# State-space weights split into f16 halves ahead of time and loaded by transposing DMAs, and a later place for the attention's maximum matmuls

### What does this kernel compute?

```python
x = x + attn_a(layernorm(x))      # 128 heads, head_dim 4, rope dim 64, softmax over 256 keys
x = x + ffn(layernorm(x))
x = x + attn_b(layernorm(x))      # the state-space block
x = x + ffn(layernorm(x))

# attn_b: H=128 heads of 64 channels, G=8 groups, N=128 states, chunks of 128 tokens
proj = einsum('bsd,ed->bse', x, in_proj_w)              # in_proj_w [18560, 512]: gate, hs, B, C, dt
hBC  = silu(causal_conv4(hBC) + conv_b)
Y    = Y_diag + Y_off + hs * D                          # decays from cumsum(dt * A)
g    = Y * silu(gate)
gg   = g * rsqrt(mean over each group of 1024 channels (g*g) + eps)
out  = einsum('bsi,oi->bso', gg * norm_w, out_proj_w)   # out_proj_w [512, 8192]
```

### Which lines change?

During the attention, each pair now also loads in f32 the two `in_proj_w` tiles and the `out_proj_w` tile of the same number (and, every fourth pair, a part of the B and C tiles). GpSimd multiplies the `out_proj_w` tile by `norm_w`, ScalarE makes the high halves, VectorE the low ones, and ScalarE's DMA queue stores the halves to internal DRAM tensors. The state-space block loads them back by DMAs with `transpose=True`, straight into the f16 operands; its TensorE transposes of weights, its cuts and the norm factor are gone. The state-space block also moves one set of transposes to another PSUM bank, and loads the decay rows ahead of the out-projection tile.

In the attention, the maximum's matmuls move from units 2 to 5 to units 4 to 7, the transpose of the maximum from unit 7 to unit 1 of the next pair, and the copy of it, its move, and VectorE's cuts of the queries move along.

```diff
+        m.pair_cut = nc.dram_tensor("pair_cut", [PAIRS, 2, 2, P, D], F16, kind="Internal").ap()
+        m.bc_cut = nc.dram_tensor("bc_cut", [4 * 2 * GROUPS, 2 * P // 4, D], F16, kind="Internal").ap()
+        m.out_cut = nc.dram_tensor("out_cut", [PAIRS, 2, D, P], F16, kind="Internal").ap()
...
@@ attention, TensorE
-                        if 2 <= u < 6 and has(pr + 2):
-                            scores_for_max(pr + 2, k + 2, 2 * u - 4)
-                            scores_for_max(pr + 2, k + 2, 2 * u - 3)
+                        if u >= 4 and has(pr + 2):
+                            scores_for_max(pr + 2, k + 2, 2 * u - 8)
+                            scores_for_max(pr + 2, k + 2, 2 * u - 7)
+                        if u == 1 and has(pr + 1):
+                            turn_max(pr + 1, k + 1)
...
-                        if u == 7 and has(pr + 2):
-                            turn_max(pr + 2, k + 2)
...
@@ attention, GpSimd, once a pair
+                    nc.gpsimd.tensor_tensor(out_raw[k % 2][:, :, :], out_raw[k % 2][:, :, :],
+                                            norm_raw[k % 2][:, :].unsqueeze(1).to_broadcast([P, DC, P]), ALU.mult
+                                            ).then_inc(out_weighted, 1)
...
@@ attention, ScalarE
+                def load_weights(pr, k):
+                    act.dma_start(pair_raw[k % 2][:, :, :], w_pairs[pr] if isinstance(pr, int) else
+                                  w_pairs[ds(pr, 1)].rearrange("t p z n -> (t p) z n")).then_inc(w_landed[k % 2], 16)
+                    act.dma_start(out_raw[k % 2][:, :, :], w_out[:, :, ds(pr * P, P)]).then_inc(w_landed[k % 2], 16)
+                    act.dma_start(norm_raw[k % 2][:, :], norm_w[ds(pr * P, P)].partition_broadcast(P)
+                                  ).then_inc(w_landed[k % 2], 16)
...
+                def store_weights(pr, k):
+                    to = m.pair_cut[ds(pr, 1)].rearrange("t a s p n -> (t p) (a s) n")
+                    act.dma_start(to, pair_p[k % 2][:, :, :, :].rearrange("p a s n -> p (a s) n")
+                                  ).then_inc(cut_stored[k % 2], 16)
+                    to = m.out_cut[ds(pr, 1)].rearrange("a s (t p) i -> (a p) (s t) i", p=P)
+                    act.dma_start(to, out_p[k % 2][:, :, :, :].rearrange("p s t i -> p (s t) i")
+                                  ).then_inc(cut_stored[k % 2], 16)
...
+                def high_parts(pr, k):
+                    act.wait_ge(w_landed[k % 2], (pr - k % 2) * 24 + 48)
+                    act.wait_ge(cut_stored[k % 2], (pr - k % 2) * 16 + 1)
+                    nc.scalar.activation(pair_p[k % 2][:, :, 0, :], pair_raw[k % 2][:, :, :], ACT.Copy, scale=WS
+                                         ).then_inc(cut_hi, 1)
+                    act.wait_ge(out_weighted, pr + 1)
+                    nc.scalar.activation(out_p[k % 2][:, 0, :, :], out_raw[k % 2][:, :, :], ACT.Copy, scale=WS
+                                         ).then_inc(cut_hi, 1)
...
                 def step(pr, k):
                     for u in range(8):
+                        if u == 0:
+                            weights(pr, k)
+                        if u == 4:
+                            high_parts(pr, k)
+                            if k % 4 == 0:
+                                high_bc(pr)
                         act.wait_ge(st_ready, pr * 8 + u + 1)
...
@@ attention, VectorE, once a pair
+                    nc.vector.scalar_tensor_tensor(pair_p[k % 2][:, :, 1, :], pair_raw[k % 2][:, :, :], WS,
+                                                   pair_p[k % 2][:, :, 0, :], ALU.mult, ALU.subtract
+                                                   ).then_inc(cut_lo, 1)
+                    nc.vector.scalar_tensor_tensor(out_p[k % 2][:, 1, :, :].rearrange("p t i -> p (t i)"),
+                                                   out_raw[k % 2][:, :, :].rearrange("p t i -> p (t i)"), WS,
+                                                   out_p[k % 2][:, 0, :, :].rearrange("p t i -> p (t i)"),
+                                                   ALU.mult, ALU.subtract).then_inc(cut_lo, 1)
...
@@ state space, loads
+    def turned_pair(sp, n, k):
+        src = m.pair_cut[ds(n, 1)].rearrange("t a s p n -> (t a s p) n")
+        sp.dma_start(w_pair[k][:, :, :], src, transpose=True).then_inc(in_landed[k], 16)
...
             def load_pair(g, j, k):
-                n = g * GP + j
-                sp.wait_ge(w_lo, g * 18 + j * 2 + CREDIT)
-                load(sp, raw[k], in_landed[k], n + HS_T, n + GATE_T)
+                sp.wait_ge(half_ready, g * 36 + j * 4 + CREDIT)
+                alone(sp, m.held)
+                turned_pair(sp, g * GP + j, k)
...
+                sp.dma_start(wout_p[:, j, :, :].rearrange("p s n -> p (s n)").unsqueeze(1) if isinstance(j, int) else
+                             wout_p[:, ds(j, 1), :, :].rearrange("p j s n -> p j (s n)"),
+                             m.out_cut[ds(n, 1)].rearrange("a s n i -> (a s n) i"), transpose=True
+                             ).then_inc(wout_landed[k], 16)
...
-                load_out(g, j, k)
                 n = g * GP + j
                 sp.wait_ge(skip_added, n * 2 - 2 + CREDIT)
+                alone(sp, m.held)
                 sp.wait_ge(off_scaled, n - 1 + CREDIT)
                 load_rows(n, k)
+                load_out(g, j, k)
...
@@ state space, TensorE, ScalarE and VectorE: turn, turn_out, cut, cut_out and their calls are gone
-                    turn(src, 0, tile + 2)
-                turn_out(g, j, k)
...
-                    cut(0, tile + 2)
-                cut_out(g, j)
...
-                    cut(1, tile + 3)
```

More of the change, by code:

```diff
@@ L23 @@
 GROUPS = 8
+B_TILE = 2 * PAIRS
 GP = PAIRS // GROUPS
@@ L556, in attention @@
         ot = [sb2(f"out_t{k}", [P, 512]) for k in range(2)]
+        pair_raw = [sb2(f"pair_raw{k}", [P, 2, D]) for k in range(2)]
+        out_raw = [sb2(f"out_raw{k}", [P, DC, P]) for k in range(2)]
+        norm_raw = [sb2(f"norm_raw{k}", [P, P]) for k in range(2)]
+        bc_raw = sb2("bc_raw", [P, D])
+        pair_p = [sb2(f"pair_parts{k}", [P, 2, 2, D], F16) for k in range(2)]
+        out_p = [sb2(f"out_parts{k}", [P, 2, DC, P], F16) for k in range(2)]
+        bc_p = sb2("bc_parts", [P, 2, D], F16)
+        w_in = d["L0_attn_b_in_proj_w"]
+        w_pairs = w_in[0:2 * PAIRS * P, :].rearrange("(z t p) n -> t p z n", z=2, p=P)
+        w_bc = w_in[B_TILE * P:(B_TILE + 2 * GROUPS) * P, :].rearrange("(q r) n -> q r n", r=P // 4)
+        w_out = d["L0_attn_b_out_proj_w"].rearrange("(t p) i -> p t i", p=P)
+        norm_w = d["L0_attn_b_norm_w"]
+        out_weighted, cut_hi, cut_lo, bc_hi, bc_lo = (
+            sem("cut_" + n) for n in ("out_weighted", "hi", "lo", "bc_hi", "bc_lo"))
+        w_landed = [sem(f"cut_w_landed{k}") for k in range(2)]
+        cut_stored = [sem(f"cut_stored{k}") for k in range(2)]
+        bc_landed, bc_stored = sem("cut_bc_landed"), sem("cut_bc_stored")
         (rope_hi, rope_split, proj_done, q_hi, q_lo, s_ready, max_done, neg_turned, neg_out, st_ready, exp_done,
@@ L640, in step @@
                         load_rope(pr + 5, k + 5)
+                    if has(pr + 1):
+                        move_max(pr + 1, k + 1)
                     if has(pr - 1):
@@ new lines, in store_bc @@
+                def store_bc(pr):
+                    act.dma_start(m.bc_cut[ds(pr, 4)].rearrange("q r n -> (q r) n").rearrange("(s p) n -> p s n", p=P),
+                                  bc_p[:, :, :]).then_inc(bc_stored, 16)
+                def high_parts(pr, k):
[6 more added lines that the diff above has]
+                                         ).then_inc(cut_hi, 1)
@@ new lines, in high_bc, with weights @@
+                def high_bc(pr):
+                    act.wait_ge(bc_landed, pr * 4 + 16)
+                    after(act, bc_stored, pr * 4)
+                    nc.scalar.activation(bc_p[:, 0, :], bc_raw[:, :], ACT.Copy, scale=WS).then_inc(bc_hi, 4)
+                def weights(pr, k):
+                    if has(pr - 1):
+                        act.wait_ge(cut_lo, pr * 2)
+                        store_weights(pr - 1, k + 1)
+                        if k % 4 == 1:
+                            act.wait_ge(bc_lo, pr + 3)
+                            store_bc(pr - 1)
+                            if has(pr + 3):
+                                load_bc(pr + 3)
+                    if has(pr + 1):
+                        load_weights(pr + 1, k + 1)
@@ L806, in step @@
                                              ACT.Exp, scale=EXP_SCALE).then_inc(exp_done, 1)
-                        if u == 0 and has(pr + 1):
-                            take_max(pr + 1, k + 1)
                         if u == 1 and has(pr + 4):
                             cut_rope(pr + 4, k + 4)
+                        if u == 2 and has(pr + 1):
+                            take_max(pr + 1, k + 1)
                         if u == 2 and has(pr - 1):
@@ L816, in step @@
```

(108 more changed lines are left out.)

75 lines of the change are left out of this document (25 added, 50 removed).

### What does the profiler show before the change?

How to read it: one execution, slowest core, us unless ns; L and a number is a source line. 1 busy time by engine, 2 the same in 40 slices (tenths; PEclk the granted TensorE clock), 3 DMA queues, 4 the chain that set the end, 5 groups by cost and what they waited for, 6 DMA issues and landing times. The chain is left out here.

```text
span 2885.1 us, 52411 instructions
## 1 busy us (share of the span) xinstructions
PE 2522.9 (87%) x15612; PEld 1332.9 (46%) x15612; DVE 1939.3 (67%) x3297; ACT 1328.3 (46%) x2068; POOL 934.8 (32%) x888
## 2 busy tenths in 40 slices
PE   6899999999999682788998989989999999989867
PEld 3344444444444231455555555555555555555543
DVE  4444555445554243698798797897896996987964
ACT  3344444544444401455355454454553653553521
POOL 1000000000000010275374473572671771762741
PEclk8899999999999886899999999999999999999978
DMA  3433333333333213233132132132231230331301
GB/s 117 126 93 91 87 90 86 90 93 87 90 86 87 68 41 22 81 117 121 33 116 91 53 112 74 62 113 65 91 113 36 103 124 17 116 114 40 110 19 44
DMA packets 205042, 239.39 MB, mean 83 GB/s; under 512 B 64512, under 2 KB 132608, under 8 KB 196800
## 3 DMA queue, kind: packets, MB, share of 16 engines
q1 hardware_dynamic: 204992, 238.77, 28.8%
HBM read 174.73 MB, written 12.85 MB: 65 GB/s over the span
## 5 line engine op out<-in xcount | busy, mean ns | idle before, releaser
L805 ACT ACTIVATE probs<-bank 128x512 f32<-128x512 f32 x512 | 304.8, 597 | 449.7 <-PE bank L730 448.0
L849 DVE TENSOR_REDUCE neg_max<-bank 128x2 f32<-128x512 f32 x512 | 329.2, 685 | 238.0 <-PE bank L711 237.5
L1141 PE MATMUL bank<-xT_hi,w_in_h 128*128 128x512 f16 x1152 | 448.0, 389 | 27.2 <-DVE conv L1442 27.1
L1141 PE MATMUL bank<-xT_lo,w_in_h 128*128 128x512 f16 x1152 | 446.8, 388 | 0.0
L1141 PE MATMUL bank<-xT_hi,w_in_l 128*128 128x512 f16 x1152 | 444.2, 386 | 0.0
L1442 DVE SCALAR_TENSOR_TENSOR conv<-bank,chan,conv 128x510 f32<-128x510 f32 (+2 forms) x480 | 351.2, 744 | 55.6 <-ACT conv L1307 27.0
L1468 DVE TENSOR_SCALAR acum_slot<-acum_slot,steps_slot 128x128 f32<-128x128 f32 x1024 | 368.1, 434 | 0.0
L1616 POOL TENSOR_TENSOR g_t<-acum_slot,cb_diag 128x512 f32<-128x512 f32 x256 | 330.3, 1311 | 12.6 <-PE bank L1181 10.9
L676 POOL COPY vals_slot<-vals 128x80 f32 (+1 forms) x64 | 16.1, 253 | 883.7 <-PE bank L741 883.7
L711 PE MATMUL bank<-key_m,q_b 89*128 89x256 f16 x1024 | 160.0, 278 | 71.2 <-DMA q_a<-q_l 68.3
L1181 PE MATMUL bank<-g_t,xdt 128*64 128x128 f32 x2048 | 142.6, 282 | 86.7 <-POOL g_t L1616 86.6
(11 more groups left out here) (212 smaller groups left out, 4387.4 us busy)
## 6 DMA issues: line engine op xcount, KB each, us to landing
acum_slot<-acum_rows SPq DMA_DIRECT2D x64, 1024.0 KB, 4.9
in_raw<-_L_attn_b_in_proj_w_dram SPq DMA_DIRECT2D x128, 256.0 KB, 4.5
rope_raw<-in_L_attn_a_Wq_rope_dram SPq DMA_DIRECT2D x64, 256.0 KB, 2.8
q_b<-q_h SPq DMA_DIRECT2D x128, 128.0 KB, 2.3
q_a<-q_h SPq DMA_DIRECT2D x128, 128.0 KB, 2.3
q_a<-q_l SPq DMA_DIRECT2D x128, 128.0 KB, 2.4
out_raw<-L_attn_b_out_proj_w_dram SPq DMA_DIRECT2D x64, 256.0 KB, 4.9
grow_slot<-grow_rows SPq DMA_DIRECT2D x128, 128.0 KB, 5.1
```

What stands on the lines that cost most here:

```text
L805: nc.scalar.activation(probs[u][:, :, :].rearrange("p e q -> p (e q)"), st_bank[u % 2][:, :], ACT.Exp, scale=EXP_SCALE).then_inc(exp_done, 1)
L849: nc.vector.tensor_reduce(neg_max[k % 2][:, e * 8 + 2 * b:e * 8 + 2 * b + 2], s_bank[n % 2][:, :] .rearrange("p (t k) -> p t k", t=2), AX. ...
L1141: last = nc.tensor.matmul(b_proj[h][:, :], x, w, start=i == 0, stop=i == len(passes) - 1)
```

### How long did it take before?

| | |
|---|---|
| time, median of 3 (lowest to highest) | 2887.07 us (2886.87 to 2889.95) |
| the profiled execution | 2886.9 us, its span 2885.1 us |
| TensorE / VectorE / ScalarE / GpSimd busy over the span | 87% / 67% / 46% / 32% |
| DMA packets | 205042, 239.39 MB, mean 83 GB/s |

### Faster or slower?

Slower: a run takes 12.1% more time than it did.

| | before | after |
|---|---|---|
| time, median of 4 | 2887.32 us (2886.87 to 2889.95) | 3242.11 us (3214.69 to 3252.65) |
| the profiled execution / its span | 2886.9 / 2885.1 us | 3241.83 / 3239.9 us |
| TensorE / VectorE / ScalarE / GpSimd busy | 87 / 67 / 46 / 32% | 80 / 60 / 40 / 31% |
| first to last exponential of the attention | 116.3 to 994.7 us | 125.3 to 1401.3 us |
| state-space block, start of the first `in_proj` matmul (a B tile's) to start of the last output matmul | 1174.6 to 2840.0 us | 1568.7 to 3195.5 us |

The changed kernel is slower: ratio 1.1212, 95% interval 1.1143 to 1.1281. The attention grew by 398 us (878 to 1276). The state-space block shrank by 38 us (1665 to 1627) and the stretch between the two by 13 us (180 to 167), so what lies behind the attention gained 52 us.

A forecast was written before the change was run, and what follows sets the result against it. VectorE was taken to bound the state-space loop and TensorE the attention. From 2887 us, 115 came off for state-space cuts and 30 for the query-row wait, giving 2742 us, range 2670 to 2850.

The forecast's parts named there:

- The queues get nearly full, so of 66 us I count 30.: Attention: DMA use per 14 us pair grows from 4.9 us to 11.4 (bytes) or 14.7 (packets), so only 30 us gained.
- The strongest rival: Attention becomes DMA-bound at 17 us a pair through costly 256-byte stores, losing 192 us: 2964 us; chance of slower 0.08.
- The cuts are off the path, since VectorE and ScalarE are under half busy.: Attention: TensorE rules (814 of 900 us busy), so some 2 us of added cuts per pair cost no time.
- The later maximum removes the 66 us wait.: Attention: moving the maximum later removes TensorE's 66.1 us wait for the query rows; 30 us of it counted.
- VectorE sets the pace in the state space, so 2.1 us of cuts a pair are worth 115 us.: State-space loop: VectorE busy 17.48 of 18 us a step; removing three cuts per pair saves 134 us, counted as 115.
- GpSimd's weights come earlier: State-space loop: GpSimd's weights, for which TensorE idled 86.6 us, depend on VectorE's differences and come 2.1 us earlier per pair.
- The transposing loads fit.: State-space block: transposing loads of 768 KB a pair take an estimated 3 us; even several times slower than plain loads they fit.

### Why was the prediction wrong?

Forecast were 2742 us, 145 us faster; measured were 3242 us, 355 us slower, outside the range. The main cause: the weights' stores and loads were issued from ScalarE's queue at the first unit of every pair, in the same microseconds as the query moves. The DMA engines were then full for some 11 to 12 us at a stretch (14 us in every fourth pair, which also moves the B and C part), the moves landed after 6.5 us (median) in place of 2.4 us, ScalarE's exponentials waited for its own issuing, and a pair of heads took 20.1 us in place of 13.96 us. With nothing changed but the unit in which the same transfers are issued (the stores ahead of the fourth of the eight units, the loads ahead of the sixth), the kernel took 2930 us in place of 3242 us. How much of that came from the late moves and how much from ScalarE's issuing was not tried apart.

**"The queues get nearly full, so of 66 us I count 30."** This is the step that failed most: it gave the attention a gain of 30 us, and the attention lost 398 us. The DMA time per pair was sized well (11.4 us by bytes; 0.62 of 20.1 us is 12.5 us), but it was compared with the pair as an average. The loop is closed through a DMA: query cut, move, the maximum's matmuls, the maxima, and behind them the next query cut in VectorE's order; by that order, which no run took apart, a late landing delays the next issue too. The mean share says nothing of that: the slow attention had 0.62, and with the transfers moved apart, and the low cuts (the remainder halves that VectorE makes) moved as well, three pairs of four took 13.4 us at a share of 0.77. The Trainium skill, "DMA: Bandwidth & Descriptors", section "Issuing engines are not separate DMA queues", says that DMAs started by different engines run on the same 16 DMA engines and interleave; the trace agrees, the moves of one queue landing in 6.5 us beside the other's burst.

**The strongest rival, 17 us a pair because small packets fill the queues (2964 us),** had the right sign and too small a size, and not the mechanism. The 256-byte packets took 18.5 ns each in the trace of the changed attention, far under the mean of 68 ns of all the packets of the attention before, and the same traffic fitted a pair of 13.4 us (15.6 us for every fourth) once transfers and cuts stood elsewhere.

**"The cuts are off the path, since VectorE and ScalarE are under half busy."** Wrong, and the second cause. With all the cuts and no traffic the kernel still took 2928 us (one execution), and TensorE waited 81.8 us for the maxima, since VectorE's 2 us of low cuts a pair stood between the fourth maximum and the fifth, and the maximum's matmuls have only two PSUM banks to run ahead in. Moving the low cuts into a gap of VectorE, one pair later, brought the kernel of 2930 us to 2847.5 us. An engine that is half idle can still be late.

**"The later maximum removes the 66 us wait."** The wait did go when the reordering was made alone (68 us over the whole attention to 0.7 us), but the time fell by 33 to 35 us only, to 2854 us; 15 us of it returned as a wait for the maxima. In the full change the same wait trebled to 203.6 us.

**"VectorE sets the pace in the state space, so 2.1 us of cuts a pair are worth 115 us."** The block lost 122 us of VectorE's busy time and 38 us of its length; a step went from 18.1 to 17.5 us (median). Ahead of the block 13 us more were gained. The step that failed is reading 17.48 busy us of 18 as work, so that each microsecond taken from VectorE shortens the step. Much of the freed time came back as idle time: VectorE's wait for the from-state matmuls (TensorE's, which apply the state carried between chunks) rose from 24.2 to 89.8 us. Nor did GpSimd's weights come earlier: TensorE's wait for them went from 86.6 to 122.5 us.

Part of VectorE's busy time, too, is waiting inside its instructions for GpSimd. Of its 1024 differences of the decays (128 columns each) in the kernel before, the 627 that met no GpSimd instruction took 0.276 us in the mean (0.284 at most), the 397 that met one 0.684 us. Those that began under a GpSimd instruction and lasted over 0.6 us ended 0.08 us behind it (169 of 172). Summed over the block, the excess is 162 us for the differences and 63 us for the additions of the off-diagonal part; in the changed kernel it is 171 and 57 us, so taking the cuts out left it as it was. When the from-state matmuls were put earlier, VectorE's wait for them fell from 82.5 to 1.3 us, the two groups grew by 65 us, and the kernel gained 13 us. The Trainium skill, "SBUF — State Buffer", section "SBUF: two separate sides", says that GpSimd and some kinds of VectorE instruction (among them those with two SBUF inputs, against a GpSimd instruction that reads SBUF) share a port pair as an exclusive lock, held for a whole instruction by whichever starts first; the trace agrees, a difference lasting up to 1.315 us beside GpSimd's of 1.27 us, though no run shows that it is this port. What sets 17.5 us in the end, GpSimd's chain or this lock, was not tried apart and stays open.

**"The transposing loads fit."** Right: they landed in 4.3 us (512 KB) and 4.9 us (256 KB, medians), and the profile names no wait of TensorE for them. The 261 GB/s that the Trainium skill gives ("DMA: Bandwidth & Descriptors", section "Latency and other measured facts"), from which 3 us for both were estimated, is neither borne out nor refuted here: the times from issue to landing hold latency too, and no run takes the two apart.

A part of the loss is TensorE's clock, which the prediction left out. In the slow attention it was granted 1.2 GHz in place of 2.4 GHz for 310 us of 1276 (9 us before), and its busy time for the same matmuls grew from 800 to 974 us; after one idle stretch of 3.83 us matmuls lasted 0.63 us in place of 0.38 us. The loss of clock went with the waits: the mean granted clock over the attention was 0.88 in the changed kernel, 0.97 with the transfers moved, 0.98 with the low cuts moved too.

### What carries over to other kernels?

Before adding "background" transfers, look at when the critical DMAs of the loop are in flight, in windows of a microsecond or two, and issue the new ones in the hole; the mean DMA share decides nothing (at 0.62 the attention took 1276 us, at 0.77 887 us). New work on a half-idle engine is free only where that engine's order has a gap; put it there, not in the middle of a row of instructions for which a fuller engine waits. And before a busy engine's time is counted as gain, see whether its instructions last longer beside another engine than alone. Here the weights split ahead of time, at the best place that was tried, left the kernel only 7 us below the one with the attention's reordering alone (2847.5 us against 2854.1 us).

### What did the runs show of the hardware?

- Issuing the same 512 KB load took ScalarE 1.08 us (median) at the first unit, beside SyncE's issues of the query moves and right behind the stores, 1.90 us there without the cuts, and 0.40 us at the sixth unit. Full DMA engines alone don't explain it: ahead of one issue of 0.40 us their share was 0.99 over a microsecond, ahead of one of 1.08 us 0.14. What does was not tried. ScalarE's exponentials stand behind the issue in order.
- The same SBUF-to-SBUF move of 128 KB landed in 2.4 us beside a quiet queue and in up to 9.1 us beside a burst from another engine's queue.
- A VectorE difference of 128 columns took 0.28 us (mean) alone and up to 1.32 us beside a GpSimd instruction, ending 0.08 us behind it; the convolution taps, of which the first operand is read from PSUM, took 0.74 us either way.
